# Sums and perceptron per tile of 128 rows instead of per pair of tiles, in a CIN recommender tower

### What does this kernel compute?

```python
e  = stack([tbl_f[ids[:, f]] for f in range(26)], axis=1)      # 512 x 26 x 32
x1 = einsum('bik,bjk,hij->bhk', e,  e, W1) + b1                # 128 outputs
x2 = einsum('bik,bjk,hij->bhk', x1, e, W2) + b2                # 128 outputs
z  = concatenate([x1, x2], axis=1).sum(axis=-1)                # 512 x 256
h  = concatenate([z, dense_ctx], axis=1)                       # 512 x 272
h  = maximum(h @ W_top1 + b_top1, 0)                           # 512 x 512
h  = maximum(h @ W_top2 + b_top2, 0)                           # 512 x 256
y  = h @ W_top3                                                # 512 x 1
```

### Which lines change?

Pairs of tiles are gone. Each tile has its own z sums and its own perceptron, at 128 columns, and on PE they stand directly behind the tile's moments and ahead of the next tile's. T becomes two buffers of 33 slots by 128 columns (the same size in all); `gmix`, z, h1 and h2 hold one tile. On ACT the evictions of tile t-1 stand between the spreads of tile t: z and h1 after the second, h2 and y after the third. SP's moves into `gmix` wait in addition for the first-layer sum of the tile before. The evictions that DVE shares are those of the last tile. `LAST` is now 3. The rest is renamed sizes.

```diff
-        region3 = sb("region3", [P, SLOTS * N])
+        region3 = sb("region3", [P, 2 * SLOTS * P])
...
-        T = region3[:, :].rearrange("p (s n) -> p s n", n=N)
+        T = region3[:, :].rearrange("p (i s n) -> p i s n", i=2, n=P)
...
-        LAST = DUOS - 1
+        LAST = TILES - 1
...
                 sp.wait_ge(t_saved[1], TURNS * (t + 1))
-                half = slice(t % DUO * P, (t % DUO + 1) * P)
+                if t:
+                    sp.wait_ge(z1_done, t)
...
             for t in range(1, TILES):
-                for g in range(NG):
-                    if t == TILES - 1 and g == HELD:
-                        save_h1(0)
-                        save_h2(0)
-                        save_y(0)
-                    spread(t, g)
+                spread(t, 0)
+                spread(t, 1)
+                save_z(t - 1)
+                save_h1(t - 1)
+                spread(t, 2)
+                save_h2(t - 1)
+                save_y(t - 1)
+                spread(t, 3)
+                spread(t, 4)
                 for k in range(TURNS):
                     save_first(t, k)
-                if t % DUO:
-                    save_z(t // DUO)
+            save_z(LAST)
             save_h1(LAST)
             save_h2(LAST)
             save_y(LAST)
...
             def z_sums(t):
                 for chunk in (0, 1):
-                    pe.wait_ge(t_saved[chunk], TURNS * DUO * (t + 1))
+                    pe.wait_ge(t_saved[chunk], TURNS * (t + 1))
...
-                weighted(p_z2[:, 0:N], [(WT[0:ROWS0, s, :], T[0:ROWS0, s, :]) for s in range(SLOTS) if s != Z1_ONE]
+                weighted(p_z2[:, 0:P], [(WT[0:ROWS0, s, :], T[0:ROWS0, t % 2, s, :]) for s in range(SLOTS) if s != Z1_ONE]
                          ).then_inc(z2_done, 1)
-                for i in range(DUO):
-                    pe.wait_ge(mix_in[DUO * t + i], 16 * MOVES)
+                pe.wait_ge(mix_in[t], 16 * MOVES)
...
-            turns(1)
-            dense_part(0)
-            z_sums(0)
-            turns(2)
-            pe.wait_ge(pairs_ready, NG * (TILES - 1) + HELD)
-            h1_sums(0)
-            h2_sums(0)
-            y_sums(0)
-            dense_part(1)
-            turns(3)
-            z_sums(1)
-            h1_sums(1)
-            h2_sums(1)
-            y_sums(1)
+            for t in range(TILES):
+                dense_part(t)
+                z_sums(t)
+                h1_sums(t)
+                h2_sums(t)
+                y_sums(t)
+                if t < LAST:
+                    turns(t + 1)
```

More of the change, by code:

```diff
@@ L8 @@
 TILES = BATCH // P
-DUO = 2
-N = DUO * P
-DUOS = TILES // DUO
 QUADS = P // EMB
@@ L52 @@
 NG = len(GROUPS)
-HELD = 3
 TURN = 4
@@ L111, in program @@
         wsym = region4[:, :].rearrange("p (s r) -> p s r", r=P)
-        h1 = region4[:, 0:TOP1 // P * N].rearrange("p (c n) -> p c n", n=N)
-        h2 = region4[:, TOP1 // P * N:(TOP1 + TOP2) // P * N].rearrange("p (c n) -> p c n", n=N)
-        region3 = sb("region3", [P, SLOTS * N])
+        h1 = region4[:, 0:TOP1].rearrange("p (c n) -> p c n", n=P)
+        h2 = region4[:, TOP1:TOP1 + TOP2].rearrange("p (c n) -> p c n", n=P)
+        region3 = sb("region3", [P, 2 * SLOTS * P])
         w2T = region3[:, 0:FIELDS * P].rearrange("p (j h) -> p j h", h=P)
-        T = region3[:, :].rearrange("p (s n) -> p s n", n=N)
+        T = region3[:, :].rearrange("p (i s n) -> p i s n", i=2, n=P)
         L = sb("L", [P, NB + 1, P])
-        gmix = sb("gmix", [P, 2, N])
+        gmix = sb("gmix", [P, 2, P])
         w1 = sb("w1", [P, FIELDS, FIELDS])
@@ L132, in program @@
         denseT = sb("denseT", [P, TILES, STEPS, QUADS])
-        z = sb("z", [P, 2, N])
+        z = sb("z", [P, 2, P])
         yrow = sb("yrow", [1, TILES, QUADS, STEPS])
@@ L179, in h1_sum, with columns @@
             bank = (p_h1, p_w)[c // 2]
-            return bank[:, c % 2 * N:(c % 2 + 1) * N]
+            return bank[:, c % 2 * P:(c % 2 + 1) * P]
         def h2_sum(c):
[L183 to L188, removed]
+            return p_x[:, P:2 * P] if c == 0 else p_z2[:, P:2 * P]
+        def columns(k):
+            return slice(k * TURN * QUADS, (k + 1) * TURN * QUADS)
         block = ctx.enter_context(nc.Block())
@@ L205, in _ @@
                 sp.wait_ge(t_saved[1], TURNS * (t + 1))
-                half = slice(t % DUO * P, (t % DUO + 1) * P)
+                if t:
+                    sp.wait_ge(z1_done, t)
                 for part, (c0, c1) in enumerate(MIX):
-                    sp.dma_start(gmix[0:(c1 - c0) * A, part, half],
+                    sp.dma_start(gmix[0:(c1 - c0) * A, part, :],
                                  L[MID:ROWS1, c0 - A:c1 - A, :]).then_inc(mix_in[t], 16)
-                sp.dma_start(gmix[MIX_ROWS[1] - MID:MIX_ROWS[1], 1, half], L[0:MID, NB, :]).then_inc(mix_in[t], 16)
-            sp.wait_ge(y_saved, DUOS)
+                sp.dma_start(gmix[MIX_ROWS[1] - MID:MIX_ROWS[1], 1, :], L[0:MID, NB, :]).then_inc(mix_in[t], 16)
+            sp.wait_ge(y_saved, TILES)
             sp.dma_start(y.rearrange("b o -> o b"), yrow[:, :, :, :].rearrange("o t q s -> o (t q s)")
@@ L262, in save_first @@
                 n, bank = TURNS * t + k, p_t[0][k % 2]
-                cols = columns(t, k)
+                cols = columns(k)
                 act.wait_ge(t_done[0], n + 1)
                 sums = bank[:, 0:TURN * SINGLES0 * QUADS].rearrange("p (b q s) -> p s b q", b=TURN, q=QUADS)
-                nc.scalar.copy(T[0:ROWS0, 0:LONG, cols].rearrange("p s (b q) -> p s b q", q=QUADS),
+                nc.scalar.copy(T[0:ROWS0, t % 2, 0:LONG, cols].rearrange("p s (b q) -> p s b q", q=QUADS),
                                sums[0:ROWS0, 0:LONG, :, :])
-                nc.scalar.copy(T[0:HALF, LONG:SINGLES0, cols].rearrange("p s (b q) -> p s b q", q=QUADS),
+                nc.scalar.copy(T[0:HALF, t % 2, LONG:SINGLES0, cols].rearrange("p s (b q) -> p s b q", q=QUADS),
                                sums[0:HALF, LONG:SINGLES0, :, :]).then_inc(t_saved[0], 1)
@@ L275, in save_z @@
                 act.wait_ge(z2_done, t + 1)
-                nc.scalar.activation(z[:, 1, :], p_z2[:, 0:N], ACT.Identity, bias=bias_k[:, 1:2]).then_inc(z_saved, 1)
+                nc.scalar.activation(z[:, 1, :], p_z2[:, 0:P], ACT.Identity, bias=bias_k[:, 1:2]).then_inc(z_saved, 1)
                 act.wait_ge(z1_done, t + 1)
-                nc.scalar.activation(z[:, 0, :], p_x[:, 0:N], ACT.Identity, bias=bias_k[:, 0:1]).then_inc(z_saved, 1)
+                nc.scalar.activation(z[:, 0, :], p_x[:, 0:P], ACT.Identity, bias=bias_k[:, 0:1]).then_inc(z_saved, 1)
             def save_h1(t):
@@ L299, in save_y @@
                 act.wait_ge(y_done, t + 1)
-                nc.scalar.copy(yrow[0:1, DUO * t:DUO * (t + 1), :, :],
-                               p_x[0:1, 0:N].rearrange("o (t s q) -> o t q s", t=DUO, q=QUADS)).then_inc(y_saved, 1)
+                nc.scalar.copy(yrow[0:1, t, :, :], p_x[0:1, 0:P].rearrange("o (s q) -> o q s", q=QUADS)).then_inc(y_saved, 1)
             for i, (j0, j1) in enumerate(W2T):
@@ L353, in save_second @@
                 bank = p_t[1][k % 2]
-                cols, here = columns(t, k), slice(k * TURN * QUADS, (k + 1) * TURN * QUADS)
+                cols = columns(k)
                 sums = bank[:, 0:TURN * SINGLES1 * QUADS].rearrange("p (b q s) -> p s b q", b=TURN, q=QUADS)
-                engine_copy(L[0:ROWS1, :, here].rearrange("p s (b q) -> p s b q", q=QUADS),
+                engine_copy(L[0:ROWS1, :, cols].rearrange("p s (b q) -> p s b q", q=QUADS),
                             sums[0:ROWS1, A - CUT:SINGLES1, :, :])
-                engine_copy(T[0:HALF, SINGLES0:SLOTS, cols].rearrange("p s (b q) -> p s b q", q=QUADS),
+                engine_copy(T[0:HALF, t % 2, SINGLES0:SLOTS, cols].rearrange("p s (b q) -> p s b q", q=QUADS),
                             sums[0:HALF, 0:NEW, :, :])
-                return engine_copy(T[HALF:P, LONG:SLOTS, cols].rearrange("p s (b q) -> p s b q", q=QUADS),
+                return engine_copy(T[HALF:P, t % 2, LONG:SLOTS, cols].rearrange("p s (b q) -> p s b q", q=QUADS),
                                    sums[0:HALF, NEW:NEW + UPPER, :, :])
@@ L539, in save_second @@
                 bank = p_t[1][k % 2]
-                cols, here = columns(t, k), slice(k * TURN * QUADS, (k + 1) * TURN * QUADS)
+                cols = columns(k)
                 dve.wait_ge(t_done[1], TURNS * t + k + 1)
                 sums = bank[:, 0:TURN * SINGLES1 * QUADS].rearrange("p (b q s) -> p s b q", b=TURN, q=QUADS)
-                nc.vector.tensor_copy(L[0:ROWS1, :, here].rearrange("p s (b q) -> p s b q", q=QUADS),
+                nc.vector.tensor_copy(L[0:ROWS1, :, cols].rearrange("p s (b q) -> p s b q", q=QUADS),
                                       sums[0:ROWS1, A - CUT:SINGLES1, :, :])
-                nc.vector.tensor_copy(T[0:HALF, SINGLES0:SLOTS, cols].rearrange("p s (b q) -> p s b q", q=QUADS),
```

(18 more changed lines are left out.)

### What did one profiled run look like?

The page is one execution under the profiler, slowest core; times in us unless marked ns, Lnnn a source line. Parts: engine busy times, 40 slices in busy tenths (PEclk is TensorE's granted clock), DMA queues, the critical chain, the costliest instruction groups (busy, mean ns, idle before and its releaser), DMA issues.

```text
span 194.0 us, 2531 instructions
## 1 busy us (share of the span) xinstructions
PE 142.2 (73%) x861; PEld 117.2 (60%) x861; DVE 97.1 (50%) x305; ACT 89.7 (46%) x298; POOL 109.2 (56%) x110
## 2 busy tenths in 40 slices
PE   0099999909995900599999705994089699799994
PEld 0095343309994600599988505994068399788882
DVE  6856399199831598255863520367962036400010
ACT  0257999974895485324100395234623733200111
POOL 3777788788877777777777777777840000000000
PEclk9999999995896975589999985699559999999999
DMA  5880010010001110001110101101100000000000
GB/s 148 335 209 12 12 17 7 11 14 14 7 12 32 21 15 14 10 15 17 31 19 11 14 14 17 14 14 15 32 14 0 0 0 3 4 20 0 0 5 0
DMA packets 8107, 5.57 MB, mean 29 GB/s; under 512 B 4477, under 2 KB 7565, under 8 KB 7966
## 3 DMA queue, kind: packets, MB, share of 16 engines
q0 software_dynamic: 3328, 1.71, 6.0%
q1 hardware_dynamic: 2862, 3.31, 5.3%
q10 hardware_dynamic: 1904, 0.38, 1.2%
HBM read 4.93 MB, written 0.00 MB: 25 GB/s over the span
## 4 chain that ended last, share of the span: by engine, by line
POOL 42%; PE 31%; issue 17%; DVE 5%; DMA 3%; ACT 1%; DVEq 0%
POOL rows L228 42%; PE p_t L593 9%; PE p_z L614 7%; PE p_t L601 5%; DVE region L447 3%; PE p_h L643 2%; PE p_w L643 2%; PE p_z L655 2%; PE p_x L655 2%; DMA idx<-in_ids 1%; DMA rows<-in_tbl,idx 1%; PE p_x L665 1%; DVE eT L436 1%; ACT region L295 1%; PE p_x L614 1%
## 5 line engine op out<-in xcount | busy, mean ns | idle before, releaser
L228 POOL DMA_INDIRECT rows<-in_tbl,idx x104 | 108.5, 1043 | 33.5 <-issue 31.4
L593 PE MATMUL p_t<-e_diag,pairs 128*124 128x108 f32 x128 | 21.0, 319 | 13.1 <-issue 8.5
L614 PE MATMUL p_z<-region 124*128 124x256 f32 x128 | 28.0, 380 | 1.0 <-ACT region L268 1.0
L593 PE MATMUL p_t<-region 128*124 128x108 f32 x128 | 18.4, 291 | 12.9 <-ACT region L258 11.8
L266 ACT COPY region<-p_t 124x352 f32<-124x352 f32 x32 | 14.4, 450 | 29.2 <-PE p_t L593 29.2
L593 PEld LDWEIGHTS p_t<-e_diag,pairs 128*124 128x124 f32 x128 | 19.0, 229 | 14.3 <-issue 14.3
L543 DVE COPY L<-p_t 74x208 f32<-74x208 f32 x24 | 8.9, 371 | 36.7 <-PE p_t L601 36.7
L614 PEld LDWEIGHTS p_z<-region 124*128 124x128 f32 x128 | 24.2, 190 | 4.4 <-ACT region L268 1.1
L593 PEld LDWEIGHTS p_t<-region 128*124 128x124 f32 x128 | 16.5, 203 | 13.5 <-issue 13.5
L436 DVE STREAM_TRANSPOSE eT<-rows 128x160 f32<-128x160 f32 (+2 forms) x20 | 9.8, 492 | 16.4 <-DMA rows<-in_tbl,idx 16.4
L447 DVE TENSOR_TENSOR pairs<-eT 128x32 f32<-128x32 f32 (+13 forms) x52 | 16.9, 393 | 0.3
(11 more groups left out here) (90 smaller groups left out, 195.9 us busy)
## 6 DMA issues: line engine op xcount, KB each, us to landing
region<-in_L_rec_W SPq DMA_DIRECT2D x1, 1664.0 KB, 8.4
rows<-in_tbl,idx POOLq DMA_INDIRECT x104, 2.4
wt<-in_W_top SPq DMA_DIRECT2D x2, 512.0 KB
w<-in_L_rec_W ACTq DMA_DIRECT2D x1, 338.0 KB, 5.9
gmix<-L SPq DMA_DIRECT2D x4, 56.0 KB
gmix<-L SPq DMA_DIRECT2D x4, 30.0 KB
gmix<-L SPq DMA_DIRECT2D x4, 28.0 KB
idx<-in_ids SPq DMA_DIRECT2D x1, 52.0 KB, 2.5
```

The lines of the kernel that those rows point to most:

```text
L228: pool.indirect_dma_start(rows[:, t, f * EMB:(f + 1) * EMB], None, tables[f], bass.IndirectOffsetOnAxis(ap=idx[:, t, f:f + 1], axis=0),).t ...
L593: last = nc.tensor.matmul(p_t[0][k % 2][0:ROWS0, b * w:(b + 1) * w].rearrange("p (q j) -> p q j", q=QUADS), pairs[t % 2][:, s, 0:ROWS0], e ...
L614: last = nc.tensor.matmul(out, w, x, start=(n == 0), stop=(n == len(terms) - 1))
```

### What were the times without the change?

| what | value |
|---|---|
| median of 3 runs | 196.22 us (194.93 to 197.3) |
| the profiled execution | 195.79 us, of which the span is 194.0 us |
| busy share of the span | PE 73%, PEld 60%, DVE 50%, ACT 46%, POOL 56% |
| chain that ended last | POOL 42%, PE 31%, issue 17%, DVE 5%, DMA 3% |
| mean granted clock of PE | 0.886 of full speed |

### What was predicted before the run?

Gathers set the pace to tile 2, then PE and ACT, then a serial tail. Tile 3's moments at 150.0, plus 22.6 to the last second-layer sum's end, 7.8 after and 1.8 outside the span: 182.2 us, range 175.5 to 189.5.

### Faster or slower?

Change in run time: -9.0%.

The changed kernel takes 178.66 us (median of 4 runs, 177.48 to 179.78) against 196.59 us before (median of 4 runs); the ratio is 0.910, 95% interval 0.901 to 0.918. A ratio and its interval are taken over the runs of a kernel that lie within 1.5% of its fastest, and none is given where that leaves a single run; medians are over all runs. The forecast was 182.2 us, range 175.5 to 189.5. The profiled run took 177.48 us, the lowest of the four, with a span of 175.7, so span against span 18.3 us are gone.

The account below looks back on a forecast made before the run.

Parts of the forecast that it names:

- both gains: Tile 3's moments start 5.5 us earlier, and the serial tail from their start is 8.1 us shorter.
- the loss at tile 1: On PE, tile 1's moments start at 86.4, 6.5 us later than before.
- One sign: Trace sign on PE: the moments of tiles 1 to 3 start near 86, 118 and 150.
- Start: Tile 0 on PE: dense part from 68.85 to 69.8, then 64 second-layer records of 7.42 us, ending at 77.2.
- Record: Each PE matmul record at 128 columns costs 0.116 us, against 0.217 at 256; 64 per tile take 7.42 us.
- Z to the next moments: From the end of a tile's 64 second-layer records to the next tile's moments: 9.2 us, set by ACT's evictions and spreads.
- The clock: PE's clock falls in each tile's 3.2 us pause, adding a mean 2.55 us to the moments; forecast case, chance 0.60.
- Tail after Z: From the end of the last tile's 64 second-layer records through perceptron and output to the span's end: 7.8 us.
- the full clock: Rival, chance 0.22: PE's clock never falls, cycle 29.2, rows hold tile 3's moments at 146.9; 176.5 us.
- The dear record of 0.137: Rival, chance 0.10: a PE record at 128 columns costs 0.137 us, 8.4 us more in all; 190.6 us.
- the sum of load and stream: Rival, chance 0.05: weight load and matmul add up at 128 columns on PE, 39.6 us more; 222 us.
- the slower rival: Chance 0.05: PE weight loads do not overlap matmuls, 222 us; decides from a record of about 0.156 us on.

Follow-up runs that it names:

- e12: The changed kernel with the last tile's second-layer sum on its first 64 columns only, against the changed kernel; 177.94 us in one run.
- e4: The changed kernel with one buffer of moments T instead of two; 179.6 us, ratio 0.911.
- e5: The changed kernel plus 13 matmuls of 128 columns in PE's pause ahead of the moments of tiles 1 to 3; 175.74 us, ratio 0.893.

### Why was the prediction right?

The time lies in the range and the mechanism was the forecast one: both gains, the loss at tile 1, and a clock that falls in each tile. One sign was missed: the moments of tile 3 start at 146.4, where the prediction said near 150, since the clock cost less. The rows, which were to allow 146.9, then came within 0.3 us of holding them, where the forecast had 3.1 us to spare; in e12 they did hold them. Term by term, the forecast span of 180.4 against the 175.7 of the profiled run:

- Start: Z of tile 0 at 76.2 for 77.2. Some 0.7 is the weight stage, which ran ahead in this run, and 0.3 the records.
- Record: 0.112 for 0.116, 7.22 for 7.42 per tile; 0.6 in the three later tiles. The reason given was that something that grows with the weights sets it. By e12 128 weight columns alone keep a record at 0.112; by the bound of the earlier trace rows 128 columns alone cost 0.111, so here the two are level. Scaling by weight columns from 124 to 128 added what was not there.
- Z to the next moments: 9.09 to 9.17 for 9.2. The order on ACT, with the third spread over layer two and two spreads behind y, came as worked out; 0.2 in all.
- The clock: 1.49, 1.60 and 1.62 for 2.55 each, 2.9 us in all. This is the term that was mis-sized. The mean of three moments was taken as the price, while it ranges from 1.5 to 3.0 (e4); in the profiled run it was at the low end, which is chance and made the miss larger.
- Tail after Z: 7.86 for 7.8.

The sum of these is 4.7, the difference (each term is rounded); against the median of 178.66 the forecast is 3.5 off. Of the rivals, the full clock did not come: the clock fell at each pause of 2.97 or 2.98 us, and e5, where fills take most of the pause away, is what that rival looks like, at 175.74 us for its 176.5. The dear record of 0.137 is excluded by 0.112, and so is the sum of load and stream, by which a record at 64 columns would also be cheaper than at 128. The 16 us gained that the slower rival speaks of are a slip: the forecast gain was 14. The Trainium skill's rule in "TensorE: Matmul & The Clock Gate", Part 3, that a load overlaps only a matmul of other row groups, disagrees with this trace: load and matmul are both busy for all 7.22 us of the last z sums, on the same 124 rows. Part 2 of that page of the Trainium skill, "LDWEIGHTS", puts a load at its columns divided by 1.2 GHz; by an estimate from that, 128 columns take 107 ns. The trace agrees with it to some 5 ns: a record costs 0.112 us.

One sentence of the prediction was too short: it costed T with two buffers at nothing because its size stays, and e4 shows that the second buffer also does nothing.

### What carries over to other kernels?

Put the work of an early tile where the engines wait for the input of a later one, and look at what stands between the last input and the last tile: here both splits were needed, and the last one gave its full gain only beside the first. Split a matmul's columns only as far as its weight load lets it: here a record at 128 columns costs half of one at 256, and one at 64 no less than at 128. Before filling a pause to keep the clock, ask what binds next; here it was the gather, 0.3 us away in one profile and already binding in another.

### What was not expected of the hardware?

The same moments, started after nearly the same pause of 2.97 or 2.98 us, cost between 1.5 and 3.0 us extra for the clock, in one run as between runs. The 104 gathers took 106.0 to 109.8 us in runs of the same kernel, which moves a kernel that waits for them by as much.
